# Attention's projection matrices: split ahead of time in the encoders' last layer, and loaded during its last tile

## Chip, cores and metric

One core of a Trainium2 chip runs the whole program. The metric is the device time of one execution in microseconds (us), lower is better. An execution has five engines: PE (TensorE, matmul), DVE (VectorE), ACT (ScalarE), POOL (GpSimd) and SP (SyncE, which here only issues transfers).

## What is computed

```python
def enc(W1, b1, g, be, W2, b2):
    h = gelu(_ln(x @ W1.T + b1, g, be))
    return (h @ W2.T + b2).reshape(Bsz, N, D)
sr = enc(er_W1, er_b1, er_g1, er_be1, er_W2, er_b2)      # real
si = enc(ei_W1, ei_b1, ei_g1, ei_be1, ei_W2, ei_b2)      # imaginary
qr, qi = heads(sr @ Wq_r.T + bq_r), heads(si @ Wq_i.T + bq_i)
kr, ki = heads(sr @ Wk_r.T + bk_r), heads(si @ Wk_i.T + bk_i)
vr, vi = heads(sr @ Wv_r.T + bv_r), heads(si @ Wv_i.T + bv_i)
...
w = softmax(sqrt(ar ** 2 + ai ** 2 + 1e-8) * HD ** -0.5)
...
```

Here x is 1024 x 2048, the hidden width is 2048, N = 4 tokens of D = 512, and 8 heads. After the attention come its output projection, an interference stage, a measurement, a normalisation and a small top network; the change doesn't touch their work.

## The kernel before

**Precision.** Every matrix product is done in three products of `float32r` parts: a factor is split into a high part (a rounded copy) and a low part (the rest), and `PARTS` lists hi x hi, hi x lo and lo x hi. So each operand must be split somewhere before PE can use it.

**Encoders** (`encoders_phase`). 68 tiles of 128 output columns go one after the other, two to a pair: first layers of both encoders and the top network's part, then the second layer of the real encoder (tiles 36 to 51) and of the imaginary one (tiles 52 to 67, the "last layer"; `EI2` = 26 and `END` = 34 are its pairs). A tile is 16 k-steps in four pieces of four; a piece needs 128 x 512 weights. SP loads a piece into `w_stage` (L136) as soon as POOL has split its predecessor (`w_split`), POOL splits it into `w_hi`, `w_lo` (L218, L221) once PE has used the piece of the tile before (`piece_used`), and PE multiplies it with the activations `mov_hi`, `mov_lo`, which fill 128 KB of each partition (L242). ACT reads the finished tile out of `ps` (L292) and stores it in the scratch `u` (L295). PE may be two tiles ahead of that read.

**Jobs for later phases.** In the pairs after `EI2`, 21 pieces (128 x 1024) of later phases' matrices are split on the way: SP loads a piece into one of three places of `load_sb` (`load_later`, L193), ACT rounds it (`round_later`, L371), DVE subtracts (L496), ACT stores both parts in the scratch `later` (`store_later`, L376). Three jobs go with a pair of tiles. SP works its list in order: `load_later` waits on DVE's `later_split`, and what stands behind it in the list waits too. The matrices Wq, Wk, Wv (`qkv`) are not among these jobs.

**End of the phase.** ACT waits for its last stores, then all engines meet at the end of the block, and the attention block begins.

**Attention** (`attention_phase`). Eight row tiles of 128 rows. At its start SP loads three small constants (L602 to L604), the real stage `sr_stage` (L608, four pieces of 256 KB in rows of 512 bytes), two of the six matrices (L620, into `k_both`), the imaginary stage `si_stage`, and the others (into `v_sb`, the last two after `mat_split`). ACT rounds each matrix (`mat_hi`, L756), DVE subtracts (`low_mat`, L835) and splits the stages (`split_s`, L846 and L852). PE projects into four banks in turn (`fill_bank`, L662: 12 matmuls): m = 0, 1 from the real stage, m = 2, 3 from the imaginary one, then the next column block. The fifth projection needs the first bank read, which ACT does (L771) after its six roundings. POOL sets constants and gathers table rows (L648).

Of the kernel before, what the change touches and what calls it, by code (L numbers as in the profile page):

```python
# [7 lines left out]
F32 = mybir.dt.float32  # L8
# [26 lines left out]
SPLIT_PER_PAIR = 3  # L35
SPLIT_WIDTH = 1024
LATER_INT, LATER_MR, LATER_MI, LATER_POST, LATER_TOP1, LATER_TOP2, LATER_WO, SPLITS = 0, 8, 10, 12, 14, 16, 17, 21


def encoders_phase(nc, t, scr):  # L40
# [8 lines left out]
    with ExitStack() as ctx:  # L49
        def sb(name, shape, dt=F32):  # L50
            return ctx.enter_context(nc.sbuf_tensor(name, shape, dt))

# [7 lines left out]

        mov = [sb("mov_hi", [P, KT, B], F32R), sb("mov_lo", [P, KT, B], F32R)]
        w_stage = sb("w_stage", [P, PIECES, KQ * P])
        w = [sb("w_hi", [P, PIECES, KQ * P], F32R), sb("w_lo", [P, PIECES, KQ * P], F32R)]
        out_sb = sb("out_sb", [P, 2, B])
        load_sb = sb("load_sb", [P, PLACES, B])
        gelu_sb = load_sb[:, 2:4, :]
        with ExitStack() as statistics:
            shift, dev, dev_sum, dev_sq, mean_bc, rstd_bc = (
                statistics.enter_context(nc.sbuf_tensor(name, [P, B], F32))
                for name in ("shift", "dev", "dev_sum", "dev_sq", "mean_bc", "rstd_bc"))  # L70
        later = sb("later", [P, SPLIT_PER_PAIR, 2, SPLIT_WIDTH], F32R)
        bias = sb("bias_cols", [P, ALL_TILES])
        ln_g = sb("ln_g", [P, 2 * ENC_TILES])
        ln_b = sb("ln_b", [P, 2 * ENC_TILES])
        averager = sb("averager", [P, P])
        eps = sb("eps", [P, 1])
        zeros = sb("zeros", [P, KQ * P])
        ps = ctx.enter_context(nc.psum_tensor("ps", [P, 2, B], F32))
        ps_mean = ctx.enter_context(nc.psum_tensor("ps_mean", [P, B], F32))
        ps_var = ctx.enter_context(nc.psum_tensor("ps_var", [P, B], F32))  # L80

# [10 lines left out]
        stored = [sem(f"stored{j}") for j in range(2)]  # L92
# [12 lines left out]
        later_loaded = [sem(f"later_loaded{j}") for j in range(SPLIT_PER_PAIR)]  # L105
        later_rounded = sem("later_rounded")
        later_split = sem("later_split")
        later_stored = [sem(f"later_stored{j}") for j in range(SPLIT_PER_PAIR)]
# [22 lines left out]
        def _(sp):  # L131
# [57 lines left out]

            def load_later(i, c):  # L190
                job = SPLIT_PER_PAIR * (i - (EI2 + 1)) + c
                sp.wait_ge(later_split, job + 1)
                sp.dma_start(load_sb[:, c, :], t["later"][job]).then_inc(later_loaded[c], 16)  # L193
# [91 lines left out]
        def _(act):  # L285
# [81 lines left out]
            def round_later(i, c):  # L367
                at = i - (EI2 + 1)
                act.wait_ge(later_loaded[c], 16 * (at + 1))
                act.wait_ge(later_stored[c], 16 * (at + 1))  # L370
                act.activation(later[:, c, 0, :], load_sb[:, c, :], ACT.Copy).then_inc(later_rounded, 1)  # L371

            def store_later(i, c):
                job = SPLIT_PER_PAIR * (i - (EI2 + 1)) + c
                act.wait_ge(later_split, SPLIT_PER_PAIR + job + 1)
                act.dma_start(scr["later"][job], later[:, c, :, :].rearrange("p x e -> p (x e)").bitcast(F32)) \  # L376
                    .then_inc(later_stored[c], 16)

            for c in range(SPLIT_PER_PAIR):
                act.sem_inc(later_stored[c], 16)  # L380
            with act.Fori(EI2 + 1, END) as i:
                out(0, 2 * i, i, summed=False)
                for c in range(2):
                    round_later(i, c)
                out(1, 2 * i + 1, i, summed=False)
                for c in range(2, SPLIT_PER_PAIR):
                    round_later(i, c)
                for c in range(SPLIT_PER_PAIR):
                    store_later(i, c)
            for c in range(SPLIT_PER_PAIR):  # L390
                act.wait_ge(later_stored[c], 16 * (SPLITS // SPLIT_PER_PAIR + 1))
            for j in range(2):
                act.wait_ge(stored[j], 16 * (ALL_TILES // 2))
                act.wait_ge(gelu_stored[j], 16 * KT)

        @block.vector
        def _(dve):
# [94 lines left out]
            dve.sem_inc(later_split, SPLIT_PER_PAIR)  # L492
            with dve.Fori(0, SPLITS // SPLIT_PER_PAIR) as i:
                for c in range(SPLIT_PER_PAIR):
                    dve.wait_ge(later_rounded, SPLIT_PER_PAIR * i + c + 1)
                    dve.tensor_tensor(later[:, c, 1, :], load_sb[:, c, :], later[:, c, 0, :].bitcast(F32),  # L496
                                      ALU.subtract).then_inc(later_split, 1)
    return sorted(x.num for x in sems)


SETS = 4
GROUPS = 16
# [4 lines left out]
ROW_TILES = B // P  # L507
SCALE = float(HD) ** -0.5
MAG_EPS = 1e-8
DK = D // P  # L510


def attention_phase(nc, t, scr, strength, used_sems):
# [8 lines left out]
    with ExitStack() as ctx:  # L522
# [3 lines left out]
        def sem(name):  # L526
            return ctx.enter_context(nc.semaphore(name))


        wts = [sb("qkv_hi", [P, 6, DK, D], F32R), sb("qkv_lo", [P, 6, DK, D], F32R)]  # L530
        s_stage = [sb(f"s{c}_stage", [P, DK, N, P]) for c in "ri"]
        s = [[sb(f"s{c}_{part}", [P, DK, SETS, P], F32R) for part in ("hi", "lo")] for c in "ri"]
        q_cat = sb("q_cat", [P, 2, 2, GROUPS, TOKENS])
        k_both = sb("k_both", [P, 2, 2, 2, GROUPS, TOKENS])
        v_sb = sb("v_sb", [P, SETS, HEADS, 2, HD])
# [6 lines left out]
        spread_t = sb("spread_t", [P, 2, 2, SETS, SUBS, TOKENS])  # L542
# [4 lines left out]
        qk_bias = sb("qk_bias", [P, 5, DK])  # L547
        v_bias = sb("v_bias", [P, HEADS])
        mag_eps = sb("mag_eps", [P, 1])
        ids = sb("ids", [P, ROW_TILES, N], I32)  # L550
# [5 lines left out]
        consts_loaded = sem("a_consts_loaded")  # L556
# [3 lines left out]
        mat_loaded = [sem(f"mat_loaded{j}") for j in range(4)]  # L560
        mat_rounded = sem("mat_rounded")
        mat_split = sem("mat_split")
        s_loaded = [sem(f"s_{c}_loaded") for c in "ri"]
        s_rounded = sem("s_rounded")
        s_split = sem("s_split")
# [24 lines left out]
        mat_hi, mat_lo = ([x[:, m, :, :].rearrange("p k e -> p (k e)") for m in range(6)] for x in wts)  # L590

        mat_stage = [x.rearrange(pattern)[:, j * DK * D:(j + 1) * DK * D] for x, pattern in
                     ((k_both[:], "p e a k g x -> p (e a k g x)"), (v_sb[:], "p g h c d -> p (g h c d)"))
                     for j in range(2)]
        mat_stage += mat_stage[2:]
# [4 lines left out]
        def _(sp):  # L600
# [1639 lines left out]
```

## Time and profile before

| | |
|---|---|
| median of three runs | 2980.24 us (2979.38 to 2980.86) |
| the profiled execution | 2982.07 us |
| its span | 2980.3 us |
| mean granted PE clock in it | 0.979 of full speed |
| busy share of the span: PE, DVE, ACT, POOL | 96%, 39%, 31%, 30% |
| DMA over the span | 394.79 MB, 132 GB/s |

All times below count from the span's start. The last layer's tiles 54 to 67 run from about 1207 to 1512 us, the attention begins after them. A row of a timeline gives the start, the duration, the engine, the line and the operation, and in brackets how long the engine stood idle before it and who released it. A busy PE is not PE at its peak; idle time of an engine that nobody waits for costs nothing.

### The profile page before, as it was taken

Reading aid. Unit: us, or ns where it says so; the run is one execution under the profiler, and the core shown is the slowest. Engines: PE = TensorE matmul, PEld = TensorE weight load, DVE = VectorE, ACT = ScalarE, POOL = GpSimd, SP = SyncE. Lnnn points to the kernel's source line nnn. Section 1 sums busy time; section 2 is a strip of 40 time slices with the busy share of each in tenths; the row PEclk is TensorE's granted clock in tenths of the full one; section 3 lists DMA queues with packets and bytes.
Section 4 is the critical chain, followed back from the end, with each engine's and each line's share of the span. In section 5 each row is a group of like instructions: output and inputs, shape, how many; then the busy total and the mean of one; then the engine's idle time right before and its main releaser. Section 6 shows DMA issues by size and latency. Waiting matters only on the chain. (4 is left out here: it accounts for less than half of the span.)

```text
span 2980.3 us, 37877 instructions
## 1 busy us (share of the span) xinstructions
PE 2851.1 (96%) x14416; PEld 2324.1 (78%) x14416; DVE 1169.8 (39%) x1206; ACT 932.8 (31%) x1260; POOL 904.2 (30%) x634
## 2 busy tenths in 40 slices
PE   8999999999999999999959999999979989899897
PEld 6888887788888888888848888888868868678775
DVE  4232356543323203000033232233336529787835
ACT  2000011100221202011125656566523225565722
POOL 5555546575445545444441000000004100100000
PEclk9999999999999999999979999999989999999998
DMA  5222215422444525445450111111059855756311
GB/s 188 71 74 70 77 65 173 171 92 71 130 150 164 183 70 187 157 150 201 172 198 30 35 49 56 56 56 56 29 174 335 277 213 196 264 208 222 117 47 64
DMA packets 156110, 394.79 MB, mean 132 GB/s; under 512 B 15761, under 2 KB 53649, under 8 KB 140306
## 3 DMA queue, kind: packets, MB, share of 16 engines
q1 hardware_dynamic: 128994, 272.26, 28.6%
q10 hardware_dynamic: 22576, 109.06, 9.2%
q0 software_dynamic: 4480, 12.65, 1.3%
q8 instruction: 39, 0.64, 0.1%
q14 instruction: 21, 0.17, 0.0%
HBM read 264.94 MB, written 128.98 MB: 132 GB/s over the span
## 5 line engine op out<-in xcount | busy, mean ns | idle before, releaser
L242 PE MATMUL ps<-mov_hi,w_hi 128*128 128x512 f32 x2176 | 674.9, 391 | 18.1 <-DVE mov_lo L401 12.3
L242 PE MATMUL ps<-mov_hi,w_lo 128*128 128x512 f32 x2176 | 671.5, 390 | 0.0
L242 PE MATMUL ps<-mov_lo,w_hi 128*128 128x512 f32 x2176 | 671.3, 390 | 0.0
L218 POOL TENSOR_TENSOR w_hi<-w_stage,zeros 128x512 fp32r<-128x512 f32 x272 | 383.1, 1408 | 663.1 <-PE ps L242 504.0
L242 PEld LDWEIGHTS ps<-mov_hi,w_hi 128*128 128x128 f32 x2176 | 408.9, 188 | 107.9 <-issue 13.0
L242 PEld LDWEIGHTS ps<-mov_lo,w_hi 128*128 128x128 f32 x2176 | 409.6, 188 | 85.5
L242 PEld LDWEIGHTS ps<-mov_hi,w_lo 128*128 128x128 f32 x2176 | 409.3, 188 | 85.3
L221 POOL TENSOR_TENSOR w_lo<-w_stage,w_hi 128x512 fp32r<-128x512 f32 x272 | 426.3, 1567 | 21.3
L292 ACT ACTIVATE out_sb<-ps,bias_cols 128x1024 f32<-128x1024 f32 x68 | 76.0, 1118 | 1055.3 <-PE ps L242 1055.3
L1502 PE MATMUL ri_banks<-int_hi,a_parts 128*128 128x512 f32 x1024 | 329.1, 401 | 22.1 <-DMA a_parts<-attn_scratch 16.8
L1502 PEld LDWEIGHTS ri_banks<-int_hi,a_parts 128*128 128x128 f32 x1024 | 195.2, 191 | 73.4 <-DMA a_parts<-attn_scratch 19.5
L1502 PE MATMUL ri_banks<-int_lo,a_parts 128*128 128x512 f32 x512 | 204.8, 400 | 0.0
L771 ACT ACTIVATE k_both<-banks,qk_bias 64x512 f32<-64x512 f32 x256 | 175.1, 684 | 78.9 <-PE banks L662 76.2
L972 POOL DMA_DIRECT2D int_stage<-in_int_w x8 | 5.5, 693 | 636.4 <-DVE o_lo L1104 634.6
L415 DVE TENSOR_TENSOR dev<-out_sb,shift 128x1024 f32<-128x1024 f32 x30 | 40.7, 1358 | 397.2 <-ACT out_sb L292 397.2
L860 DVE TENSOR_TENSOR masked<-ps_x,same_row 128x256 f32<-128x256 f32 x64 | 27.2, 425 | 353.8 <-PE ps_x L686 353.8
L496 DVE TENSOR_TENSOR later<-load_sb,later 128x1024 fp32r<-128x1024 f32 x21 | 25.1, 1224 | 308.8 <-ACT later L371 308.8
L401 DVE TENSOR_TENSOR mov_lo<-load_sb,mov_hi 128x1024 fp32r<-128x1024 f32 x48 | 75.9, 1604 | 169.4 <-ACT mov_hi L327 168.9
L662 PE MATMUL banks<-sr_hi,qkv_hi 128*128 128x512 f32 x256 | 104.3, 407 | 32.8 <-DVE qkv_lo L835 28.1
L1145 PE MATMUL wo_banks<-o_hi,wo_hi 128*128 128x512 f32 x256 | 101.0, 394 | 17.7 <-DMA wo_lo<-later_scratch 17.7
L1502 PEld LDWEIGHTS ri_banks<-int_lo,a_parts 128*128 128x128 f32 x512 | 97.8, 191 | 23.2
L459 DVE TENSOR_TENSOR load_sb<-load_sb,mean_bc 128x1024 f32<-128x1024 f32 x32 | 49.2, 1539 | 143.3 <-DMA load_sb<-u_scratch 143.3
(206 smaller groups left out, 3950.6 us busy)
## 6 DMA issues: line engine op xcount, KB each, us to landing
w_stage<-in_w_enc SPq DMA_DIRECT2D x272, 256.0 KB, 2.8
a_parts<-attn_scratch SPq DMA_DIRECT2D x64, 1024.0 KB, 4.9
u_scratch<-out_sb ACTq DMA_DIRECT2D x68, 512.0 KB, 2.6
attn_scratch<-attn_sb ACTq DMA_DIRECT2D x32, 1024.0 KB, 7.6
later_scratch<-later ACTq DMA_DIRECT2D x21, 1024.0 KB, 7.2
load_sb<-u_scratch SPq DMA_DIRECT2D x32, 512.0 KB, 5.2
h_scratch<-load_sb ACTq DMA_DIRECT2D x32, 512.0 KB, 5.0
load_sb<-h_scratch SPq DMA_DIRECT2D x32, 512.0 KB, 4.8
```

Of the source, the lines that this page charges most:

```text
L218: pool.tensor_tensor(w[0][:, q, :], w_stage[:, q, :], zeros[:], ALU.add) \
L221: pool.tensor_tensor(w[1][:, q, :], w_stage[:, q, :], w[0][:, q, :].bitcast(F32), ALU.subtract).then_inc(w_split, 1)
L242: last = pe.matmul(ps[:, j, half * HALF:(half + 1) * HALF], w[wp][:, q, kk * P:(kk + 1) * P], mov[mp][:, k, half * HALF:(half + 1) * HALF] ...
L292: act.activation(out_sb[:, j, :], ps[:, j, :], ACT.Identity, bias=bias[:, bass.ds(tile, 1)]).then_inc(tile_out, 1)
L401: dve.tensor_tensor(mov[1][:, k, :], load_sb[:, k % PLACES, :], mov[0][:, k, :].bitcast(F32), ALU.subtract) \
L415: dve.tensor_tensor(dev[:], out_sb[:, j, :], shift[:], ALU.subtract).then_inc(centred, 1)
L459: dve.tensor_tensor(load_sb[:, j, :], load_sb[:, j, :], mean_bc[:], ALU.subtract) \
L662: last = pe.matmul(banks[:, x % BANKS, :], lhs, rhs, start=n == 0, stop=n == len(products) - 1)
L771: return act.activation(dst.rearrange("p g x -> p (g x)"), banks[src, (4 * et + m) % BANKS, :], ACT.Identity, scale=scale, bias=qk_bias[sr ...
L860: dve.tensor_tensor(masked[:].rearrange("p g m b -> p (g m) b"), ps_scores.rearrange("p (x b) -> p x b", b=GR), same_row[:].unsqueeze(1).b ...
L1145: last = pe.matmul(banks[:, DK * c + et, :], wts[wp][:, c, k, et * P:(et + 1) * P], o[op][:, c, k, :], start=n == 0, stop=n == 3 * DK - 1)
L1502: last = pe.matmul(banks[:, j, n, :, :].rearrange("p c e -> p (c e)"), a[:, x, ap, k, n * P:(n + 1) * P], int_w.parts[wp][:, n, KH * kh + ...
```

## The change

1. The six matrices Wq, Wk, Wv join the jobs (12 pieces of 128 x 1024, at the front of the list `later`; 33 jobs in all). Three jobs now go with each tile rather than each pair; ACT rounds three and stores three after each tile. The last two pairs of the encoders are written out, and the last jobs belong to tile 64.
2. `AttentionInputs` allocates the attention's buffers over the encoders': the split matrices (`mats`, 96 KB of a partition) lie over `mov_hi` and the first half of `mov_lo`, the stages over `load_sb`, the split real stage over `later`, the split imaginary stage over the end of `mov_lo`.
3. SP loads both stages and all matrices inside the encoders' block: the real stage once all jobs are split, three of the imaginary stage's four pieces once tile 66 is stored, and each matrix (four loads of 128 x 1024, high and low parts from `later`) as soon as PE has used the quarter of tile 67's activations that lies under it. The fourth piece needs tile 67 itself and is loaded in the attention block.
4. DVE splits the real stage in the encoders' block, the imaginary one in the attention's. ACT's and DVE's work on the matrices in the attention block goes, as does ACT's wait for the last stores. PE waits for a matrix's four loads (`mat_loaded`) in place of `mat_split`. The small constants are loaded ahead of the jobs.

```diff
+class AttentionInputs:
+    PLACE = (0, 4, 1, 5, 2, 3)
+    FREED_BY = (0, 0, 1, 1, 2, 3)
...
+        self.mats = sb("qkv", [P, 6, 2, DK, D], F32R)
...
+    def load_mat(self, eng, scr, m):
+        load_later_matrix(eng, scr["later"], LATER_QKV + 2 * m, [self.part(x, m) for x in range(2)],
+                          self.mat_loaded[m])
...
@@ encoders, SP @@
-            with sp.Fori(EI2 + 1, END) as i:
-                weights(2 * i)
-                for c in range(2):
-                    load_later(i, c)
-                weights(2 * i + 1)
-                for c in range(2, SPLIT_PER_PAIR):
-                    load_later(i, c)
+            with sp.Fori(EI2 + 1, END - 2) as i:
+                for j in range(2):
+                    weights(2 * i + j)
+                    for c in range(SPLIT_PLACES):
+                        load_later(i, SPLIT_PLACES * j + c)
+            weights(2 * (END - 2))
+            for c in range(SPLIT_PLACES):
+                load_later(END - 2, c)
+            weights(2 * (END - 2) + 1)
+            weights(2 * (END - 1))
+            sp.wait_ge(later_split, SPLIT_PLACES + SPLITS)
+            sp.wait_ge(load_used[3], filled_before(2, KT - 1) + 1)
+            att.load_s(sp, scr, 0, 0)
+            weights(2 * (END - 1) + 1)
+            sp.wait_ge(stored[0], 16 * (ALL_TILES // 2))
+            sp.wait_ge(stored[1], 16 * (ALL_TILES // 2 - 1))
+            att.load_s(sp, scr, 0, 1, ks=range(DK - 1))
+            for m in range(6):
+                sp.wait_ge(piece_used, PIECES * (ALL_TILES - 1) + att.FREED_BY[m] + 1)
+                att.load_mat(sp, scr, m)
@@ encoders, ACT: later_jobs(i, cs) rounds the three jobs cs, then stores them @@
-            for c in range(SPLIT_PER_PAIR):
-                act.wait_ge(later_stored[c], 16 * (SPLITS // SPLIT_PER_PAIR + 1))
+            with act.Fori(EI2 + 1, END - 2) as i:
+                for j in range(2):
+                    out(j, 2 * i + j, i, summed=False)
+                    later_jobs(i, range(SPLIT_PLACES * j, SPLIT_PLACES * (j + 1)))
...
@@ encoders, DVE, at its end @@
+            for c in range(SPLIT_PLACES):
+                dve.wait_ge(later_stored[c], 16 * (SPLITS // SPLIT_PLACES + 1))
+            dve.wait_ge(att.s_loaded[0], 16 * DK)
+            att.split_s(dve, 0, 0)
@@ attention, SP @@
+            for j in range(2):
+                sp.wait_ge(att.u_stored[j], 16 * (ALL_TILES // 2))
+            att.load_s(sp, scr, 0, 1, ks=range(DK - 1, DK))
-            for m in range(6):
-                if m == 0:
-                    load_s(0, 0)
-                if m == 2:
-                    load_s(0, 1)
-                if m >= 4:
-                    sp.wait_ge(mat_split, m - 1)
-                sp.dma_start(mat_stage[m], t["qkv"][m]).then_inc(mat_loaded[m % 4], 16)
@@ attention, PE: begin and attend @@
-                pe.wait_ge(mat_split, m + 1)
+                pe.wait_ge(mat_loaded[m], 64)
@@ attention, ACT @@
-            for m in range(6):
-                act.wait_ge(mat_loaded[m % 4], 16 * (m // 4 + 1))
-                act.activation(mat_hi[m], mat_stage[m], ACT.Copy).then_inc(mat_rounded, 1)
@@ attention, DVE @@
-            split_s(0, 0)
-            for m in range(2):
-                low_mat(m)
             split_s(0, 1)
-            for m in range(2, 6):
-                low_mat(m)
```

**SP in the last layer's loop.** A pair's round in the middle: before, two jobs stand between the weights of its two tiles (the second of them is the first two rows here) and one stands after the second tile's:

```order
L193 ISA [waits later_split]
L193 DMA load_sb<-in_later 128x1024
L135 ISA
L136 ISA [waits w_split]
L136 DMA w_stage<-in_w_enc 128x512
```

In the change, as the written-out last pairs show it, three loads stand between the weights of each two tiles, and the real stage's loads wait for the last split ahead of the last tile's weights:

```order
L225 DMA w_stage<-in_w_enc 128x512 [waits w_split] x4
L284 DMA load_sb<-in_later 128x1024 [waits later_split] x3
L225 DMA w_stage<-in_w_enc 128x512 [waits w_split] x8
L92 DMA sr_stage<-u_scratch 128x4x128 [waits load_used3,later_split]
L92 DMA sr_stage<-u_scratch 128x4x128 x3
L225 DMA w_stage<-in_w_enc 128x512 [waits w_split] x4
L92 DMA si_stage<-u_scratch 128x4x128 [waits u_stored1,u_stored0]
```

Weights of a tile now stand behind three loads that wait for splits, and the stages have moved ahead of the block's end.

**SP at the start of the attention block.** Before, all loads stood there:

```order
L599 UNCONDITIONAL_BRANCH
L601 ISA
L602 DMA qk_bias<-in_qk_bias 128x16
L603 DMA v_bias<-in_v_bias 128x8
L604 DMA ids<-in_ids 128x32
L608 DMA sr_stage<-u_scratch 128x4x128 x4
L620 DMA k_both<-in_qkv 128x2048 x2
L608 DMA si_stage<-u_scratch 128x4x128 x4
L620 DMA v_sb<-in_qkv 128x2048 x4
```

Now the matrices' 24 loads stand ahead of the branch into the attention block (its line is L685), and one piece of the imaginary stage behind it:

```order
L92 DMA si_stage<-u_scratch 128x4x128 x3
L1063 DMA qkv<-later_scratch 128x1024 x24
L135 UNCONDITIONAL_BRANCH
L685 UNCONDITIONAL_BRANCH
L92 DMA si_stage<-u_scratch 128x4x128
```

What moved: six matrices and seven stage pieces to before the block's end; the eighth piece is now last in SP's list.

## Rows read from the trace of the kernel before

**Rows 1.** Timeline of PE around the end of the encoders: start, us, engine, line, operation.
```profile
1511.60 0.61 PE L242 MATMUL ps<-mov_hi,w_lo 128*128 128x512 f32 x2
...
1540.32 0.77 PE L662 MATMUL banks<-sr_hi,qkv_hi 128*128 128x512 f32 x1 [28.10 <-DVE qkv_lo L835]
...
1549.52 0.49 PE L662 MATMUL banks<-si_hi,qkv_hi 128*128 128x512 f32 x1 [1.92 <-DVE qkv_lo L835]
...
1561.60 0.80 PE L662 MATMUL banks<-sr_hi,qkv_hi 128*128 128x512 f32 x1 [4.71 <-ACT q_cat L771]
```

**Rows 2.** Windows: stretch, length, busy PE, PEld, DVE, ACT, POOL, clock, DMA, GB/s.
```profile
1561.60:1567.60 6.00, 6.00 (x14) 4.74 (x15) 1.00 (x1) 5.89 (x8) 4.78 (x5) 0.50 0.54 128
...
24.80:28.20 3.40, 3.40 (x10) 2.66 (x9) 2.96 (x2) 1.65 (x2) 2.77 (x2) 0.50 0.85 290
...
500.00:510.00 10.00, 8.43 (x38) 6.66 (x37) 7.28 (x4) 1.11 (x1) 9.50 (x6) 1.00 0.48 162
```

**Rows 3.** Timeline of ACT in the last layer and at the attention's start.
```profile
1403.63 1.12 ACT L292 ACTIVATE out_sb<-ps,bias_cols 128x1024 f32<-128x1024 f32 x1 [18.99 <-PE ps L242]
...
1405.42 2.01 ACT L371 ACTIVATE later<-load_sb 128x1024 fp32r<-128x1024 f32 x2 [0.67 <-ACT out_sb L292]
...
1512.36 1.11 ACT L292 ACTIVATE out_sb<-ps,bias_cols 128x1024 f32<-128x1024 f32 x1 [17.88 <-PE ps L242]
...
1545.03 1.92 ACT L756 ACTIVATE qkv_hi<-v_sb 128x2048 fp32r<-128x2048 f32 x1 [4.38 <-DMA v_sb<-in_qkv]
...
1558.37 1.91 ACT L756 ACTIVATE qkv_hi<-v_sb 128x2048 fp32r<-128x2048 f32 x1 [2.26 <-DMA v_sb<-in_qkv]
1560.18 1.36 ACT L771 ACTIVATE q_cat<-banks,qk_bias 64x512 f32<-64x512 f32 x2
```

**Rows 4.** Timeline of SP's issues, in the last layer and in the attention.
```profile
1407.91 1.47 SPq L193 DMA_DIRECT2D load_sb<-in_later  x2
...
1529.63 6.48 SPq L608 DMA_DIRECT2D si_stage<-u_scratch  x4
1536.15 15.94 SPq L620 DMA_DIRECT2D v_sb<-in_qkv  x4
```

**Rows 5.** Windows read for the last column, the rate of all transfers.
```profile
1516.00:1522.00 6.00, 0.00 (x0) 0.00 (x0) 0.45 (x1) 0.00 (x0) 0.00 (x0) 0.53 1.00 415
...
1392.00:1395.00 3.00, 3.00 (x15) 2.49 (x14) 0.00 (x0) 0.00 (x0) 2.30 (x2) 1.00 0.96 337
...
1559.00:1563.00 4.00, 1.40 (x3) 1.16 (x4) 2.29 (x1) 3.94 (x6) 3.39 (x3) 0.72 1.11 281
2207.00:2211.00 4.00, 0.00 (x0) 0.00 (x0) 3.08 (x2) 0.00 (x0) 0.00 (x0) 0.50 1.00 378
```

**Rows 6.** Timeline of DVE: the split of the imaginary stage.
```profile
1542.89 1.48 DVE L846 CAST si_hi<-si_stage 128x512 fp32r<-128x512 f32 x4
1544.30 2.52 DVE L852 TENSOR_TENSOR si_lo<-si_stage,si_hi 128x512 fp32r<-128x512 f32 x4
```

**Rows 7.** DMA queues from 1392 to 1395 us: packets, MB, share (q10 ACT's, q1 SP's).
```profile
q10 hardware_dynamic: 84, 0.69, 70.2%
q1 hardware_dynamic: 85, 0.32, 26.3%
```

**Rows 8.** Timeline of POOL: the split of one piece of weights.
```profile
1419.82 1.30 POOL L218 TENSOR_TENSOR w_hi<-w_stage,zeros 128x512 fp32r<-128x512 f32 x1 [2.77 <-PE ps L242]
1421.20 1.29 POOL L221 TENSOR_TENSOR w_lo<-w_stage,w_hi 128x512 fp32r<-128x512 f32 x1
```

**Rows 9.** Timeline of PE: three starts that waited, in earlier stages.
```profile
23.36 0.69 PE L242 MATMUL ps<-mov_hi,w_hi 128*128 128x512 f32 x2 [1.96 <-DVE mov_lo L401]
...
502.94 0.73 PE L242 MATMUL ps<-mov_hi,w_hi 128*128 128x512 f32 x2 [1.57 <-POOL w_lo L221]
...
548.82 0.74 PE L242 MATMUL ps<-mov_hi,w_hi 128*128 128x512 f32 x2 [2.06 <-POOL w_lo L221]
```

**Rows 10.** DMA issues of the page: KB each, median us to landing.
```profile
si_stage<-u_scratch SPq DMA_DIRECT2D x32, 256.0 KB, 5.1
```

More of the change, by code:

```diff
@@ new lines, in part, with load_s @@
+    def part(self, x, m):
+        return self.mats[:, self.PLACE[m], x]
+    def load_mat(self, eng, scr, m):
+        load_later_matrix(eng, scr["later"], LATER_QKV + 2 * m, [self.part(x, m) for x in range(2)],
+                          self.mat_loaded[m])
+    def load_s(self, eng, scr, tile, c, ks=range(DK)):
+        source = scr["u"][L1_TILES + ENC_TILES * c:L1_TILES + ENC_TILES * (c + 1)] \
+            .rearrange("(n k) p (t b) -> t p k n b", k=DK, b=P)
+        for k in ks:
+            eng.dma_start(self.s_stage[c][:, k, :, :], source[tile, :, k, :, :]).then_inc(self.s_loaded[c], 16)
@@ L53, in encoders_phase @@
+def encoders_phase(nc, t, scr, att_ctx, att_consts):
+    with ExitStack() as ctx:
         sems = []
@@ L91, in encoders_phase @@
         tile_out = sem("tile_out")
-        stored = [sem(f"stored{j}") for j in range(2)]
+        stored = att.u_stored
         centred = sem("centred")
@@ L188, in _ @@
             fill(2, EI2)
+            att_consts.load(sp, t)
             def load_later(i, c):
@@ L365, in _ @@
             refill(2, EI2)
[L367 to L377, printed above, removed]
@@ L379, in _, with later_jobs @@
-            for c in range(SPLIT_PER_PAIR):
-                act.sem_inc(later_stored[c], 16)
[L381 to L390, printed above, removed]
-                act.wait_ge(later_stored[c], 16 * (SPLITS // SPLIT_PER_PAIR + 1))
+            def later_jobs(i, cs):
+                for c in cs:
+                    place, turn = c % SPLIT_PLACES, 2 * (i - (EI2 + 1)) + c // SPLIT_PLACES
+                    act.wait_ge(later_loaded[place], 16 * (turn + 1))
+                    act.wait_ge(later_stored[place], 16 * (turn + 1))
+                    act.activation(later[:, place, 0, :], load_sb[:, place, :], ACT.Copy) \
+                        .then_inc(later_rounded, 1)
+                for c in cs:
+                    place = c % SPLIT_PLACES
+                    job = SPLIT_PER_PAIR * (i - (EI2 + 1)) + c
+                    act.wait_ge(later_split, SPLIT_PLACES + job + 1)
+                    act.dma_start(scr["later"][job],
+                                  later[:, place, :, :].rearrange("p x e -> p (x e)").bitcast(F32)) \
+                        .then_inc(later_stored[place], 16)
@@ L527, in sem @@
             return ctx.enter_context(nc.semaphore(name))
[L530 to L535, printed above, removed]
+        strength, qk_bias, v_bias, ids = consts.strength, consts.qk_bias, consts.v_bias, consts.ids
+        s, q_cat, k_both, v_sb, spread_t = att.s, att.q_cat, att.k_both, att.v_sb, att.spread_t
         masked = sb("masked", [P, SETS, 2 * N, GR])
@@ L559, in attention_phase @@
         gathered = sem("gathered")
[L560 to L565, printed above, removed]
         bank_full = sem("bank_full")
```

186 lines of the change are left out of this document (107 added, 79 removed).

## Prediction

> **What bounds the kernel now.** I read the page first: TensorE (PE) is busy for 96% of the span, so a change can win only where PE stands still or runs at half clock, or lose by making it stand. Next I read PE's timeline around the passage from the encoders to the attention phase, because the change touches only that passage and the layer ahead of it. The last encoder matmul ends at 1511.60 + 0.61 = 1512.21 [rows 1]; I call this instant E. PE then stands 28.10 us until VectorE (DVE) has made the first low part `qkv_lo`, projects two banks, stands 1.92 us for the next low part, and stands 4.71 us at 1561.60 until ScalarE (ACT) has read the first bank [rows 1]. In the windows view PE has the granted clock 0.50 for the 6.00 us after that [rows 2]. So the fifth projection starts at E + 49.4 with only four projections behind it. A projection is 12 matmuls. An encoder tile is 96, and two ACT reads of `ps` five tiles apart (1403.63 and 1512.36) give 108.73 / 5 = 21.75 us for one [rows 3], 0.227 us a matmul and 2.7 us a projection. Four are 10.9 us, so 49.4 - 10.9 = 38.5 us are lost here.
>
> The timelines of the other engines tell why. ACT rounds the six matrices one by one as they land, the last from 1558.37, and reads its first bank (`q_cat`) only after that, at 1560.18 [rows 3]: it works in order. SyncE (SP) can issue nothing before the attention block has begun; its `si_stage` loads are issued at 1529.63, the four last matrices behind them [rows 4].
>
> **Removed.** Six ACT roundings (1.91 us each [rows 3]), six DVE subtractions, the split of the real stage on DVE, the three loads of constants and ACT's wait for its last stores all leave the passage. With them go PE's three stops. What ends last after that is the question.
>
> **The new end of the passage.** SP's queue now carries, from the moment PE frees the first quarter of the encoder's last tile (E - 3/4 x 21.75 = E - 16.3): three of four pieces of the imaginary stage (3 x 0.262 MB in 512-byte rows), six matrices already split (6 x 2.097 = 12.58 MB in 4 KB rows, twice the bytes of before), and last the fourth piece, because it needs the output of the last tile and is issued in the next block. ACT's store of that tile (0.524 MB) shares the engines. Rates from rows: 281 GB/s for 512-byte rows (1559 to 1563), 378 GB/s for matrix loads from this same scratch (2207 to 2211) [rows 5]. That is 0.786 / 0.281 = 2.8, 12.58 / 0.378 = 33.3, 0.524 / 0.378 = 1.4 and 0.262 / 0.281 = 0.9, together 38.4 us: the fourth piece lands at E + 22.1. DVE splits the stage after its last piece: from 1542.89 to 1544.30 + 2.52 = 3.93 us [rows 6]. PE's third projection (m = 2) waits for that and starts at E + 26.0. The first two, 5.4 us, run long before, since their matrices land by about E - 3 (2.8 us and two of six matrices, 11.1 us, after E - 16.3) and the real stage is split a tile earlier. Two more projections, 5.4 us, and the fifth starts at E + 31.4 instead of E + 49.4. I let PE lose the same to the half clock after this stop as after the one at 1561.60. **Gain: 18.0 us.**
>
> Bounds: at the best rate for large rows, 415 GB/s (stores, 1516 to 1522 [rows 5]), the matrices take 30.3 us and the gain is 21; at the worst mixed rate, 337 GB/s (1392 to 1395 [rows 5]), 37.3 us and 14. I take 378, the row with the same source and row size.
> The Trainium skill, "DMA: Bandwidth & Descriptors", section "Where 436 GB/s comes from", says that transfers between HBM and SBUF are bound by the HBM side at some 358 GB/s. The trace speaks against it as a hard limit, with 378 and 415 GB/s [rows 5]; by the rule the matrices would take 35.1 us and the gain would be 16.2.
>
> Free here: SP's last matrix issues come after E and hold up the block's exit. Issues can drag (four `si_stage` issues took 6.48 us, 1.6 each, where two `load_sb` issues at 1407.91 took 1.47 [rows 4]), but PE needs only the first two projections done by E + 26.0, so the block may begin as late as E + 20. Were that cover gone, each us would count. Rounding of later matrices on ACT and DVE: 12 jobs more at about 1.0 and 1.2 us, in a layer where ACT idles about 18 us of each tile (17.88 before the read at 1512.36 [rows 3]); nothing. DVE's new waits (last stores, real stage) have only the split of the real stage behind them, two tiles ahead of its need. POOL's constants for the attention follow the barrier as before, and nobody needs them ahead of E + 22.
>
> **What is added: traffic in the layer ahead.** Jobs rise from 21 to 33, at three per tile in place of three per two. At the end of each of the ten tiles 54 to 63 (numbered as the program does) ACT stores three jobs (8 KB rows, 384 packets) while SP loads the next three (4 KB rows, 384 packets). The weights that PE needs one tile later are queued on SP **behind** these loads, which wait for DVE's splits of the same tile end. Before, SP asked for a piece as soon as POOL had split its predecessor, most of a tile sooner. When both queues are full they take turns packet by packet: 85 and 84 packets in 3 us, 28 per us each [rows 7]. Counted from a tile's end (1403.48, 0.15 us ahead of ACT's read): SP's first load is issued 4.4 us on, at 1407.91 [rows 4]; ACT's rounding begins 1.9 us on (1405.42, 2.01 us for two [rows 3]), so three end at 5.0 and its stores start. I let both streams run from 5.6, about half a microsecond after the issue; 384 / 28 = 13.7 us, to 19.3; the first 256 KB of weights takes 0.7 us at 378 GB/s, to 20.0. POOL splits it in 1421.20 + 1.29 - 1419.82 = 2.7 us [rows 8]: 22.7, and PE wants it at 21.75. So PE starts 1.0 us late. A tile that starts 1.0 us late ends 22.75 us after the instant from which its successor's weights are counted, so the successor is on time. Five late starts in ten tiles: **cost 5 us.**
>
> Bounds: if the two streams ran one after the other at their own rates, 3.15 MB / 0.415 + 1.57 / 0.378 = 11.7 us, weights would come 1.0 us early: no cost. Above, the trace has starts that waited for `w_lo` in an earlier stage, 1.57 and 2.06 us [rows 9]; at 2 us the cost is 10. The clock: those two stops left it at 1.00 in the windows read (one, 500 to 510, is shown [rows 2]), while a stop of 1.96 us at 23.36 was followed by 3.4 us at 0.50 [rows 2, 9], 1.7 us lost. At 1.0 us I count nothing for it.
>
> **Sum.** -18 + 5 = -13 us. The profiled execution took 2982.07 us (span 2980.3), so 2969.1; the median of before, 2980.24, lies 1.83 lower, so 2967.
>
> **Rivals.**
> 1. *No late weights*: the streams overlap better than in the 3 us read, and -18 stands alone: 2962. For it: the margin is 1 us, and the mixed rate is read from two short stretches. Against: the queues do take turns, and 337 GB/s is below either alone. Chance 0.22.
> 2. *Slower, by late weights*: the price per late start grows to 3.4 us and each is followed by a half-clock stretch costing 1.7: 5 x 5.1 = 25.5, less 18: +7.5, 2988. Place: the first matmul of every second tile in the last layer. It decides from 1.9 us late (5 x 3.6 = 18). For it: 12 tiles' worth of such load was never in the trace. Against: total traffic per tile leaves some 2 us spare. Chance 0.08, of which 0.02 ends near no change.
> 3. *The change doesn't do what it says fully*: matrices at 337 GB/s (gain 14) and weights 2 us late (cost 10): -4, 2976. Here the added bytes take back what the early start gives. Chance 0.12.
> 4. *The fourth piece is not held behind the matrices*: issued at about E + 5 and landed 5.1 us later, the median of `si_stage` [rows 10], then split by E + 14: the fifth projection at E + 19.4, a gain of 30, and with 5 lost 2955. Against: matrices issued after `si_stage` (1536.15 [rows 4]) landed after it; ACT took the first at 1545.03 [rows 3], when DVE had begun the stage at 1542.89 [rows 6]. Chance 0.06.
>
> **How the numbers follow.** The forecast has 0.52: its own range is a gain of 16 to 20 less a cost of 2.5 to 9, thus 2963 to 2973. A measurement of this kernel can tell 0.2%, 6.0 us, from no change. Forecast, rival 1 and rival 4 are faster by more: 0.80. Rival 3 and the mild part of 2 are within: 0.14. The rest of 2 is slower: 0.06. The range must reach from rival 1 with its better rate (2959) to rival 3 (2976); I set 2957 to 2978, which leaves out rivals 2 and 4.
>
> **What would show it.** Right: PE's first attention matmul 3 to 5 us after the last encoder matmul; a second stop of about 15 us ahead of the first `si` projection, released by DVE's `si_lo`; no stop for `q_cat`; five stops of about 1 us on POOL's `w_lo` in the last layer. Wrong: stops on `w_lo` in every tile or over 2 us (rival 2), none (rival 1), a `si_lo` that ends by E + 15 (rival 4), or a PE held by matrices rather than by the stage.

## The result, and the profile after

| | before | after |
|---|---|---|
| median of five executions each, beside one another | 2979.38 us (2978.34 to 2980.86) | 2965.27 us (2965.03 to 2970.88) |
| ratio, 95% interval | | 0.9956 (0.9942 to 0.9971) |
| the profiled execution, its span | 2982.07, 2980.3 us | 2965.27, 2963.5 us |
| mean granted PE clock in it | 0.979 | 0.986 |

The change is 14.1 us faster by the medians; forecast were 13. The time is best read at three instants that both traces have: the ACT read of tile 55 (near the start of the loop with the jobs), E (the end of the last encoder matmul), and a later one, the first `ps_x` matmuls of the attention that waited for ACT's `o_sb`. I call that one the mark. PE's timeline before has it at 1630.62:

```profile
1630.62 1.58 PE L699 MATMUL ps_x<-spread_t,v_sb 128*128 128x128 f32 x12 [0.58 <-ACT o_sb L793]
```

PE's timeline after, rows as in [rows 1]; the row at 1552.42 is the fifth projection:

```profile
1517.86 0.61 PE L349 MATMUL ps<-mov_hi,w_lo 128*128 128x512 f32 x2
...
1526.58 0.76 PE L734 MATMUL banks<-sr_hi,qkv 128*128 128x512 f32 x1 [8.10 <-ACTq L820]
...
1545.40 0.79 PE L734 MATMUL banks<-si_hi,qkv 128*128 128x512 f32 x1 [10.81 <-DVE si_lo L105]
...
1552.42 0.39 PE L734 MATMUL banks<-sr_hi,qkv 128*128 128x512 f32 x1
...
1618.52 6.10 PE L771 MATMUL ps_x<-spread_t,v_sb 128*128 128x128 f32 x48 [0.57 <-ACT o_sb L862]
```

E is now 1517.86 + 0.61 = 1518.47. Of the three stops before (28.10, 1.92, 4.71 us) two are left, 8.10 and 10.81, and nothing waits for `q_cat`. From E to the mark PE took 1630.62 - 1512.21 = 118.41 us and now takes 1618.52 - 1518.47 = 100.05: **18.4 us gained in the passage.** The mark itself comes only 12.1 us sooner, since E comes 6.26 us later. The rest of the 16.8 us between the two spans, 4.7 us, lies behind the mark, where the change has no work: over the ten profiled executions of this study the span less the mark goes from 1345.0 us (the change's) to 1349.8, and it is 1349.7 before. A second profile of the change (e7 below) has 1349.5 there, so that part is scatter between executions.

What filled the passage is in SP's timeline, which answers to [rows 4]:

```profile
1500.67 1.49 SPq L92 DMA_DIRECT2D si_stage<-u_scratch  x3
1502.20 23.30 SPq L1063 DMA_DIRECT2D qkv<-later_scratch  x24
1526.45 0.38 SPq L92 DMA_DIRECT2D si_stage<-u_scratch  x1
```

and in DVE's, which answers to [rows 6]:

```profile
1541.29 1.54 DVE L99 CAST si_hi<-si_stage 128x512 fp32r<-128x512 f32 x4 [12.45 <-DMA si_stage<-u_scratch]
1542.74 2.52 DVE L105 TENSOR_TENSOR si_lo<-si_stage,si_hi 128x512 fp32r<-128x512 f32 x4
```

The matrices are issued from E - 16.3 on. The fourth stage piece goes out at 1526.45 = E + 8.0, and DVE gets it at 1541.29 = E + 22.8: 14.8 us from issue to landing, behind the matrices. PE starts its third projection 26.9 us after E. Windows of the change (columns as in [rows 2]): the passage's transfers, a piece of each stretch at half clock behind the two stops, the jobs' loads and stores behind one tile of the last layer, and that layer.

```profile
1506.20:1540.30 34.10, 20.29 (x79) 15.92 (x77) 0.39 (x1) 6.71 (x9) 11.01 (x13) 0.82 1.03 396
1526.60:1530.00 3.40, 3.40 (x8) 2.72 (x9) 0.39 (x1) 0.00 (x0) 2.67 (x3) 0.50 1.03 414
1545.40:1548.20 2.80, 2.80 (x7) 2.25 (x8) 0.00 (x0) 0.00 (x0) 1.97 (x3) 0.50 0.45 87
1414.80:1427.00 12.20, 12.20 (x55) 10.10 (x55) 3.45 (x2) 0.00 (x0) 2.29 (x2) 1.00 1.00 391
1200.00:1518.00 318.00, 313.14 (x1375) 257.35 (x1374) 73.43 (x41) 48.18 (x47) 163.67 (x108) 1.00 0.64 245
```

The transfers ran at 396 GB/s for 34 us. The 5 us that PE lost ahead of E stand in its timeline of the last layer:

```profile
1341.39 0.74 PE L349 MATMUL ps<-mov_hi,w_hi 128*128 128x512 f32 x2 [1.38 <-POOL w_lo L328]
...
1386.39 0.73 PE L349 MATMUL ps<-mov_hi,w_hi 128*128 128x512 f32 x2 [1.14 <-POOL w_lo L328]
...
1431.14 0.74 PE L349 MATMUL ps<-mov_hi,w_hi 128*128 128x512 f32 x2 [0.93 <-POOL w_lo L328]
```

and in the table of what PE waited for from 1200 to 1518 us (in total, times, longest):

```profile
PE ps L349 <- POOL w_lo L328: 4.9, 6, 1.4
```

Before, the same table has no row in that stretch. The reads of tile 55 in ACT's timelines, before and after, and that of tile 67 after (before it is the row at 1512.36 of [rows 3]):

```profile
1251.24 1.12 ACT L292 ACTIVATE out_sb<-ps,bias_cols 128x1024 f32<-128x1024 f32 x1 [17.86 <-PE ps L242]
```
```profile
1250.79 1.12 ACT L399 ACTIVATE out_sb<-ps,bias_cols 128x1024 f32<-128x1024 f32 x1 [16.88 <-PE ps L349]
...
1518.51 1.11 ACT L399 ACTIVATE out_sb<-ps,bias_cols 128x1024 f32<-128x1024 f32 x1 [20.50 <-PE ps L349]
```

From the one read to the other it was 1512.36 - 1251.24 = 261.12 us before, and is 267.72 after. **6.6 us are lost in the last layer**, so a start that waits costs on the mean 0.3 us more than its idle time. The reads of four tiles in a row, from ACT's timeline, show a rhythm:

```profile
1340.15 1.11 ACT L399 ACTIVATE out_sb<-ps,bias_cols 128x1024 f32<-128x1024 f32 x1 [16.91 <-PE ps L349]
...
1363.70 1.12 ACT L399 ACTIVATE out_sb<-ps,bias_cols 128x1024 f32<-128x1024 f32 x1 [18.80 <-PE ps L349]
...
1385.38 1.11 ACT L399 ACTIVATE out_sb<-ps,bias_cols 128x1024 f32<-128x1024 f32 x1 [16.91 <-PE ps L349]
...
1408.65 1.12 ACT L399 ACTIVATE out_sb<-ps,bias_cols 128x1024 f32<-128x1024 f32 x1 [18.53 <-PE ps L349]
```

the tiles took 23.55, 21.68 and 23.27 us: late, on time, late. Only the later starts alternate so (tiles 58, 60, 62 and 64). The first three late ones, tiles 56, 57 and 58, follow each other, with 0.19, 0.46 and 0.77 us. What a late start waits for stands in the other engines' timelines behind that last read, whose tile ended at 1408.50 (0.15 ahead of it). SP's issues:

```profile
1413.94 4.80 SPq L284 DMA_DIRECT2D load_sb<-in_later  x3
1418.96 6.64 SPq L225 DMA_DIRECT2D w_stage<-in_w_enc  x4
```

ACT's issues of the jobs' stores:

```profile
1413.94 4.85 ACTq L485 DMA_DIRECT2D later_scratch<-later  x3
```

POOL's splits of the last old and the first new piece:

```profile
1412.65 2.28 POOL L325 TENSOR_TENSOR w_hi<-w_stage,zeros 128x512 fp32r<-128x512 f32 x1
1415.02 2.15 POOL L328 TENSOR_TENSOR w_lo<-w_stage,w_hi 128x512 fp32r<-128x512 f32 x1
1428.46 1.29 POOL L325 TENSOR_TENSOR w_hi<-w_stage,zeros 128x512 fp32r<-128x512 f32 x1 [11.29 <-DMA w_stage<-in_w_enc]
1429.82 1.26 POOL L328 TENSOR_TENSOR w_lo<-w_stage,w_hi 128x512 fp32r<-128x512 f32 x1
```

And DVE's three subtractions for the jobs:

```profile
1411.57 6.68 DVE L603 TENSOR_TENSOR later<-load_sb,later 128x1024 fp32r<-128x1024 f32 x3 [17.07 <-ACT later L479]
```

Loads and stores go out together 5.4 us after the tile's end, POOL gets the weights at + 20.0 and is done at + 22.6, and PE wanted them at + 21.75.

The first late start, of tile 56, differs from the others. From DVE's, POOL's and PE's timelines:

```profile
1232.05 3.50 DVE L603 TENSOR_TENSOR later<-load_sb,later 128x1024 fp32r<-128x1024 f32 x3 [48.80 <-ACT later L479]
```
```profile
1248.14 1.29 POOL L325 TENSOR_TENSOR w_hi<-w_stage,zeros 128x512 fp32r<-128x512 f32 x1 [16.48 <-DMA w_stage<-in_w_enc]
```
```profile
1250.85 0.73 PE L349 MATMUL ps<-mov_hi,w_hi 128*128 128x512 f32 x2 [0.19 <-POOL w_lo L328]
```

There the three subtractions took 3.50 us, and the loads went out 4.5 us after the tile's end (1233.44; the end is 1228.97, 0.15 ahead of the read at 1229.12). POOL got the weights at + 19.2, and PE stood 0.19 us. In the ten later rounds the subtractions took 5.9 to 6.7 us.

### The profile page after: what moved, and what is told of

Read it like the earlier page. It is cut to its first block and busy times, and to the rows that moved or that the text cites. A ratio compares the mean times of both kernels' runs of the same rounds, so it can differ in the third digit from the quotient of the medians.

```text
span 2963.5 us, 37949 instructions
## 1 busy us (share of the span) xinstructions
PE 2845.6 (96%) x14416; PEld 2317.9 (78%) x14416; DVE 1202.1 (41%) x1212; ACT 931.6 (31%) x1266; POOL 917.4 (31%) x634
## 5 line engine op out<-in xcount | busy, mean ns | idle before, releaser
L325 POOL TENSOR_TENSOR w_hi<-w_stage,zeros 128x512 fp32r<-128x512 f32 x272 | 394.7, 1451 | 646.5 <-PE ps L349 384.6
L328 POOL TENSOR_TENSOR w_lo<-w_stage,w_hi 128x512 fp32r<-128x512 f32 x272 | 438.8, 1613 | 21.3
L734 PE MATMUL banks<-si_hi,qkv 128*128 128x512 f32 x512 | 166.9, 397 | 10.8 <-DVE si_lo L105 10.8
L734 PE MATMUL banks<-sr_hi,qkv 128*128 128x512 f32 x512 | 168.2, 397 | 8.1 <-ACTq L820 8.1
L603 DVE TENSOR_TENSOR later<-load_sb,later 128x1024 fp32r<-128x1024 f32 x33 | 67.4, 2094 | 211.3 <-ACT later L479 211.3
L734 PEld LDWEIGHTS banks<-si_hi,qkv 128*128 128x128 f32 x512 | 96.8, 189 | 33.2 <-issue 11.2
L734 PEld LDWEIGHTS banks<-sr_hi,qkv 128*128 128x128 f32 x512 | 97.3, 190 | 29.9 <-issue 8.5
```

What stands on the lines that cost most here:

```text
L325: pool.tensor_tensor(w[0][:, q, :], w_stage[:, q, :], zeros[:], ALU.add) \
L328: pool.tensor_tensor(w[1][:, q, :], w_stage[:, q, :], w[0][:, q, :].bitcast(F32), ALU.subtract).then_inc(w_split, 1)
L734: last = pe.matmul(banks[:, x % BANKS, :], lhs, rhs, start=n == 0, stop=n == len(products) - 1)
```

## The experiments

Theory: the passage is bound by the fourth stage piece, which stands behind the matrices in SP's queue, and the last layer loses by weights that stand behind the jobs' loads. Rivals: the memory's share rather than the place in a queue; and late starts that are given back elsewhere. The first four kernels ran on one chip (before there: 2981.17 us, 15 executions), the other four on another (2980.23 us, 9).

**e1, weights ahead of the jobs.** SP asks for a tile's weights one tile sooner, ahead of the job loads:

```diff
+            weights(2 * (EI2 + 1))
             with sp.Fori(EI2 + 1, END - 2) as i:
                 for j in range(2):
-                    weights(2 * i + j)
+                    weights(2 * i + j + 1)
                     for c in range(SPLIT_PLACES):
                         load_later(i, SPLIT_PLACES * j + c)
-            weights(2 * (END - 2))
+            weights(2 * (END - 2) + 1)
             for c in range(SPLIT_PLACES):
                 load_later(END - 2, c)
-            weights(2 * (END - 2) + 1)
             weights(2 * (END - 1))
```

> The change with one edit: SP asks for the weights of the coming tile ahead of the three job loads, not behind them. Traffic, splits and stores stay. Theory (the last layer lost 6.6 us because weights stood behind loads that wait for splits): the five or six starts that wait for w_lo go, the last encoder matmul ends 6.6 us sooner, at about 1511.7, and the time is 6.6 us under that of the change. Rival (the loss is contention: POOL's splits took 1.5 us on average where they took 1.3 before, DVE's 2.1 where 1.2, and the two streams slow each other): the starts stay late by most of that, gain under 2 us.

Measured: 2965.14 us (2961.89 to 2968.78), ratio 0.9942 (0.9928 to 0.9955). No start of the last layer waits for `w_lo` any more, and tiles 55 to 67 take 261.02 us, so the place of the weights in SP's list was what made them late. The median did not show it: the 6.6 us expected are missing, and it is the change's to 0.1 us, taken on another chip. Its profiled execution, the slowest of its five, had lost time far ahead of the edit (tile 55 is read 5.2 us later than in the change), at a stop of 3.89 us:

```profile
504.13 1.22 PE L349 MATMUL ps<-mov_hi,w_hi 128*128 128x512 f32 x2 [3.89 <-POOL w_lo L328]
```

and a half-clock stretch around it (clock 0.53 over 502.6 to 509.4); before has 1.57 us there [rows 9]. So this pair alone settles nothing, and both kernels were run again side by side (e7, e8 below).

**e2, the values' matrices last.** The last two of the six matrices are loaded behind the fourth piece:

```diff
-            for m in range(6):
+            for m in range(4):
                 sp.wait_ge(piece_used, PIECES * (ALL_TILES - 1) + att.FREED_BY[m] + 1)
                 att.load_mat(sp, scr, m)
...
             att.load_s(sp, scr, 0, 1, ks=range(DK - 1, DK))
+            for m in range(4, 6):
+                att.load_mat(sp, scr, m)
```

> The change with one edit: the two matrices of the values (m = 4, 5) are issued behind the imaginary stage's fourth piece, in the attention block, not ahead of it. Theory (the third projection waits for the fourth piece, which stands behind 12.58 MB in SP's queue): the piece lands two matrices sooner, 10.8 us, and the first si projection starts 10 to 11 us sooner after the last encoder matmul, at E + 16 in place of E + 27; the time falls by 9 to 11 us. Rival (the block's late start, or the matrices m = 2, 3, hold that projection): it moves by less than 4 us.

Measured: 2959.82 us (2958.25 to 2962.17), ratio 0.9928 (0.9914 to 0.9941). Its last encoder matmul ends at 1518.54; PE's stops behind it:

```profile
1521.13 0.47 PE L736 MATMUL banks<-sr_hi,qkv 128*128 128x512 f32 x1 [2.58 <-ACTq L822]
1537.25 0.79 PE L736 MATMUL banks<-si_hi,qkv 128*128 128x512 f32 x1 [8.78 <-DVE si_lo L105]
```

The third projection starts at E + 18.7 in place of 26.9, and E to the mark is 93.05 us, 7.0 less. Both are short of the expectation (E + 16, and 9 to 11 us in the time): by medians the kernel is 5.5 us under the change's result. The first attention matmul now comes 2.6 us after E: it was SP's 24 issues that held the block's exit to E + 8.1. The late weights remain (9 waits on `w_lo`, 2.7 us).

**e3, both edits.**

> Both edits. If the two losses are apart from each other, the gains add: 6.6 + 10, about 16 to 17 us under the change, 2948 to 2950. If one of them hides the other, the sum is visibly less than that of the two runs alone.

Measured: 2953.31 us (2953.25 to 2955.07), ratio 0.9907 (0.9892 to 0.9923). No wait for `w_lo` in the last layer, third projection at E + 19.3, E to the mark 93.54 us. Beside e2 on the same chip it is 6.5 us shorter: the late weights' cost by whole executions, where e2's trace has 266.44 - 261.02 = 5.4 us from tile 55 to 67. The gain in all, 12 us under the change's result, is less than the 16 to 17 expected, as the passage gave 7 and not 10. SP's and DVE's timelines behind E = 1510.67 show why:

```profile
1518.67 0.38 SPq L92 DMA_DIRECT2D si_stage<-u_scratch  x1
```
```profile
1525.94 1.44 DVE L99 CAST si_hi<-si_stage 128x512 fp32r<-128x512 f32 x4 [10.38 <-DMA si_stage<-u_scratch]
```

The fourth piece goes out at E + 8.0 as in the change, although the block begins at E + 2.6: SP waits for the store of the last tile. From issue to DVE's start it still takes 7.3 us.

**e4, the traffic alone.** Before with the change's 33 jobs, three per tile, and nothing else: the matrices' parts are stored but not used, and the attention is that of before.

> The kernel before with the twelve more jobs of the change (three per tile, in the order of the change), whose split matrices nobody reads: the attention still loads and splits its own. Theory: the last layer loses the same 6 to 7 us to late weights; on the other side the last jobs end two tiles sooner, so the block's exit no longer waits some 10 us for three stores of 1 MB, and the stop of 28.1 us falls to 19 to 21. Together -1 us (-3 to +1) against before. Rival (late weights in the change come from its new tail, not from the jobs): no w_lo stops in the last layer and -8 us.

Measured: 2977.93 us (2975.13 to 2985.45), ratio 0.9992 (0.9983 to 1.0001): a sum of two opposite terms. What PE waited for in its last layer (the table of waits):

```profile
PE ps L249 <- POOL w_lo L228: 3.1, 6, 1.3
```

and its stops behind E = 1516.74 in its timeline:

```profile
1537.48 0.77 PE L673 MATMUL banks<-sr_hi,qkv_hi 128*128 128x512 f32 x1 [20.73 <-DVE qkv_lo L846]
1546.64 0.49 PE L673 MATMUL banks<-si_hi,qkv_hi 128*128 128x512 f32 x1 [1.88 <-DVE qkv_lo L846]
1558.50 0.80 PE L673 MATMUL banks<-sr_hi,qkv_hi 128*128 128x512 f32 x1 [4.49 <-ACT q_cat L782]
```

The jobs alone bring the late weights: from the read of tile 55 to that of tile 67 it took 266.75 us, 5.6 more than before. They also shorten the first stop from 28.10 to 20.73 us, where the difference is that the jobs and their stores end at tile 64, three tiles ahead of the passage: SP's first load of the attention block goes out at E + 4.5 (1521.21) in place of E + 12.4 (1524.56). E to the mark is 110.87 us, 7.5 less than before. Taken in this order, some 7.5 of the change's 18.4 us come with the jobs' earlier end, and 10.8 (110.87 to 100.05) with the matrices and the stages loaded ahead; the other order was not run.

**e5, m = 3 behind the fourth piece too.** e3 with three matrices ahead of it:

```diff
-            for m in range(4):
+            for m in range(3):
...
-            for m in range(4, 6):
+            for m in range(3, 6):
                 att.load_mat(sp, scr, m)
```

> E is the end of the last encoder matmul. This kernel is e3_both (weights ahead of the matrices' jobs, values matrices last) with matrix m=3 also moved behind the fourth stage piece in SP's queue; only m=0 to 2 stand before it. In e3_both the fourth piece began to arrive only when m=3 had landed (E+11.4) and was complete at E+15.3, the store of the last tile having landed at E+8.0; third projection E+19.4. Theory (SP's order holds the piece): complete at about E+12 (8.0 store, 1 issue, some 3 for start and 512 KB), DVE's split 4.0 behind it, third projection at about E+15.5 to E+16, 3.5 to 4 us sooner than in e3_both, so about 2949.5 us. Rival (the piece is held by the memory's share, not by its place): third projection still E+19 or later and 2953 us, and m=3 lands later than needed, a new stop before the fourth projection.

Measured: 2949.53 us (2947.74 to 2953.20), ratio 0.9895 (0.9880 to 0.9910), the fastest kernel of this study, 30.7 us under before on its chip. SP's timeline behind E = 1513.09:

```profile
1518.61 0.38 SPq L92 DMA_DIRECT2D si_stage<-u_scratch  x1
1519.04 7.38 SPq L1065 DMA_DIRECT2D qkv<-later_scratch  x12
```

DVE's:

```profile
1523.97 1.49 DVE L99 CAST si_hi<-si_stage 128x512 fp32r<-128x512 f32 x4 [6.01 <-DMA si_stage<-u_scratch]
1525.39 2.52 DVE L105 TENSOR_TENSOR si_lo<-si_stage,si_hi 128x512 fp32r<-128x512 f32 x4
```

and PE's two stops:

```profile
1515.68 0.76 PE L736 MATMUL banks<-sr_hi,qkv 128*128 128x512 f32 x1 [2.58 <-ACTq L822]
1528.05 0.79 PE L736 MATMUL banks<-si_hi,qkv 128*128 128x512 f32 x1 [5.35 <-DVE si_lo L105]
```

The piece takes 5.4 us from issue to DVE's start, in place of 14.8 in the change: near the 5.1 of [rows 10]. The third projection starts at E + 15.0 and the fourth waits for nothing, so m = 3 is in time. Not all of the 4.3 us against e3 comes from the queue: 2.5 lie ahead of the issue (E + 5.5 in place of E + 8.0, as the last tile's store lands sooner) and 1.9 behind it. What is left of the stop is a chain of its own: the last tile's store (to E + 5.5), the load (to E + 10.9), the split (to E + 14.8).

**e6, the fourth piece on ACT's queue.** The change, with that one load issued by ACT:

```diff
-            for j in range(2):
-                sp.wait_ge(att.u_stored[j], 16 * (ALL_TILES // 2))
-            att.load_s(sp, scr, 0, 1, ks=range(DK - 1, DK))
...
             act.sem_inc(o_out, 2)
+            for j in range(2):
+                act.wait_ge(att.u_stored[j], 16 * (ALL_TILES // 2))
+            att.load_s(act, scr, 0, 1, ks=range(DK - 1, DK))
```

> The change, but with the fourth stage piece issued by ACT in the attention block, ahead of its other work, with ACT waiting for the last stores; SP's 24 matrix loads stay as in the change. Theory (the piece is late because it stands behind the matrices in SP's queue): on ACT's queue it shares the memory packet by packet, is complete at about E+12 to E+14, DVE's split ends by E+18, the two first projections (from E+8.2, 5.1 us each) end at E+18.4, and the third starts with a stop of at most 1 us, some 8.5 us sooner than the change's E+27.0: about 2957 us. Rival (the memory is full with matrices until E+22 and the piece has to share it whatever its queue): complete at E+18 or later, third projection at E+22 or later, 2960 to 2965 us. The late weights remain (6 us in the last encoder layer).

Measured: 2963.43 us (2961.41 to 2966.89), ratio 0.9944 (0.9930 to 0.9957), third projection at E + 22.8. The rival's numbers hold here (third projection at E + 22 or later, 2960 to 2965), the theory's do not: out of SP's queue, the third projection is some 4 us sooner than in the change (4.1 against its first profile, 3.9 against e7's), where 8.5 were expected. Its place in SP's list was part of the delay, but as long as the matrices run it has to share the engines with them, and the DMA queues from 1532 to 1536 us (packets, MB, share) show on which terms:

```profile
q1 hardware_dynamic: 368, 1.34, 87.5%
q10 hardware_dynamic: 362, 0.19, 16.3%
```

Equal counts of packets, as in [rows 7], but a packet of the stage (q10) holds 512 bytes and one of the matrices (q1) up to 4096. The piece went at 0.19 MB in 4 us, some 46 GB/s, and DVE began 10.9 us after its issue. I had overlooked that a turn carries an eighth of the bytes here. The Trainium skill, "DMA: Bandwidth & Descriptors", section "Queues, rings and completion order", says that each engine goes round its queues packet by packet, a packet there being several descriptors; equal counts agree with equal turns, and this trace does not show how many entries go together.

**e7 and e8, the change and e1's kernel side by side.**

> The change itself, on the same chip as e8_weights_again, since the medians of the change and of e1_weights_ahead came from two chips and cannot tell 6 us at this scatter. Theory (late weights cost 6 us): this one is 5 to 7 us longer than e8_weights_again. Rival (the tiles' stops are given back elsewhere, by a clock that drops less or a passage that starts earlier): within 2 us of it.

> The kernel of e1_weights_ahead, beside the change on one chip. Theory (late weights cost 6 us): 0.9935 of the kernel before or less and 5 to 7 us under e7_change_again. Rival: within 2 us of it.

Measured: the change 2967.36 us (2964.57 to 2973.23), ratio 0.9958 (0.9944 to 0.9971); with weights ahead 2962.61 us (2960.64 to 2966.19), ratio 0.9941 (0.9928 to 0.9955). 4.75 us apart, a little under the 5 to 7 expected. The two sets of executions overlap, so the medians alone do not settle it against the rival's 2; the traces do. What PE waited for in the last layer of the first (the second has no such row):

```profile
PE ps L349 <- POOL w_lo L328: 4.3, 5, 1.5
```

From tile 55 to tile 67 the two took 267.52 and 261.02 us, 6.5 apart; E to the mark was 100.01 and 100.09 us, the same. So the late weights cost 6.5 us in the trace, and nothing gives them back in the passage or behind the mark (1349.5 and 1349.8 us).

## Why the prediction was right, and where its steps were off

**The gain of the passage: 18.0 forecast, 18.4 measured**, and by the mechanism named: PE's three stops went, and the third projection waited for the imaginary stage, whose last piece stood behind the matrices, E + 26.0 forecast and E + 26.9 measured. Rival 4 (the piece not held) was wrong for the change; e5 shows that a version without the hold exists and what it is worth (E to the mark 88.54 us). Two terms inside were off and nearly cancelled. The matrices came at 396 GB/s in the window above, over the 378 taken from [rows 5]; but that window opens 5.5 us after the first stage piece was issued (1500.67 to 1506.20), where 2.8 us were given to the three pieces, and the fourth piece landed at E + 22.8 where E + 22.1 was forecast. The rule of the Trainium skill that the prediction weighed ("DMA: Bandwidth & Descriptors", section "Where 436 GB/s comes from": some 358 GB/s) does not hold here as a limit, with 396 and 414 GB/s in windows of 34 and 3.4 us.

**The block's exit** was put at 3 to 5 us after E by the first attention matmul; it came at E + 8.1, as 24 issues of SP took 23.30 us. This detail missed, so the second stop was 10.8 us and not about 15, and it cost nothing, as the text had it: the cover reached to E + 20. e2 shows both halves: with 8 fewer issues the matmul comes at E + 2.6.

**The clock**: the loss after the stop was set equal to that after 1561.60 before, whose 6.00 us at 0.50 [rows 2] lost some 3 us. The stretch behind the first stop cost nothing, since PE would only have stood longer for the stage. Behind the second, the third and fourth projections took 1552.42 - 1545.40 = 7.0 us where 5.4 were given: 1.6 us lost, 1.3 less than before. That and the third projection's delay of 0.9 us are the whole difference between 18.0 and 18.4, so the agreement to 0.4 us is in part luck.

**The late weights: 5 forecast, 6.6 measured** (6.4 in e7). For tile 64 the chain was right to a tenth at its end, weights at + 20.0 and POOL done at + 22.6 (forecast 20.0 and 22.7), but by two errors that cancelled. Both streams together ran at 391 GB/s from 1414.8 to 1427, in place of the 337 of [rows 5]; and SP's first load went out at + 5.4 where 4.4 was forecast, since it waits for DVE's first subtraction, and a subtraction took 2.2 us on the mean of the three rather than 1.2. In the first round, where DVE was not slowed, the load did go out at + 4.5, and PE was 0.19 us late rather than 1.0. So the price of 1.0 us rested on luck: the forecast did not know of the slowing that made up for its rate. The rhythm of one late start in two tiles held only from tile 58 on, and six starts waited where five were counted; e2, with the same jobs, has nine, of at most 0.5 us each. The mean cost of a start was 1.1 us. e1, e3 and e8 remove the stops by the weights' place alone, e4 brings them by the jobs alone.

**The sum**: -18.4 + 6.6 = -11.8 by the two traces at the mark (12.1 there, with 0.4 us of head start ahead of tile 55), -14.1 and -12.9 by two sets of medians, -13 forecast. The 2 us between lie within the scatter behind the mark. Rival 1 had the right time for e8's kernel, 2962 forecast and 2962.6 measured, rival 3's worst rates did not occur, and rival 2 (starts over 1.9 us late) did not either: the longest wait was 1.4 us (1.5 in e7), and the last layer kept the clock at 1.00.

## What to carry to other kernels

A load that needs the newest data belongs ahead, in its queue, of bulk that is needed later: moving three of six matrices behind one 256 KB piece brought 11.5 us from E to the mark (e5), more than half of what the whole change brought there. The newest data has a chain of its own (store, load, split), and the store sets when the piece can go at all. A second queue is no substitute where its packets are an eighth as long (e6: 4 us). When a queue's list waits on another engine, look at what stands behind the wait: weights put one entry sooner gave back 6.5 us by e3 beside e2 and 4.75 by e8 beside e7.

## What the runs showed of the hardware

DVE and POOL slow each other here. Three subtractions of DVE (L603) took 6.68 us in the change while POOL split weights, whose two operations took 2.28 and 2.15 us in place of 1.28 and 1.29. In the last layer the means are, for 54 POOL operations each, before and after:

```profile
L218 POOL TENSOR_TENSOR w_hi<-w_stage,zeros 128x512 fp32r<-128x512 f32 x54 | 70.3, 1301 | 149.6 <-PE ps L242 149.6
```
```profile
L325 POOL TENSOR_TENSOR w_hi<-w_stage,zeros 128x512 fp32r<-128x512 f32 x54 | 83.8, 1553 | 132.6 <-DMA w_stage<-in_w_enc 101.2 <-PE ps L349 31.4
```
```profile
L603 DVE TENSOR_TENSOR later<-load_sb,later 128x1024 fp32r<-128x1024 f32 x33 | 67.4, 2094 | 211.3 <-ACT later L479 211.3
```

```profile
L603 DVE TENSOR_TENSOR later<-load_sb,later 128x1024 fp32r<-128x1024 f32 x33 | 38.5, 1221 | 231.9 <-ACT later L479 231.9
```

DVE's subtraction took 1224 ns on the mean before, now 2094. The last row is e1's: with the same 33 jobs and their traffic, but the weights ahead, it is 1221. So the jobs and their traffic alone do not slow DVE; the slowed rounds are those in which POOL splits at the same time, and the late weights bring that about: POOL then splits four pieces without a pause around the tile's end (from 1404.79 to 1417.17 in the round above). With the weights ahead the two overlap less: in e5 three subtractions took 3.50 us, beside one POOL operation of 2.24. The Trainium skill, "SBUF — State Buffer", section "Who interferes with whom", says that a DVE instruction with two SBUF inputs contends with a GpSimd instruction that reads SBUF, over ports that one of them locks at a time. The trace agrees in the main: alone, three subtractions (3 x 1.22) and the POOL work beside them (1.1 us left of one operation, and two of 1.29) would be 7.4 us, and they took 6.68 together, so most of it ran one after the other. The prediction had none of this; it is why job loads left at + 5.4. No experiment took the contention away by itself: the first round, without it, was 0.19 us late and the later ones up to 1.4, but what share of the 6.6 us is its own stays open.
